# One unit of a query projection behind four pairs' scores, and one pair's exponentials ahead of two evictions

## The chip, the cores and the metric

The kernel runs on one core of one Trainium2 chip. The metric is the device time of one execution in microseconds (us), as the median of several runs. A core has five engines that run their own instruction queues, each in order, and meet only at semaphores: TensorE (PE; its weight loads are listed as PEld), VectorE (DVE), ScalarE (ACT), GpSimd (POOL) and SyncE (SP), which issues the DMA transfers.

## The reference

One decoder layer on eight sequences (batches) of 256 tokens of width 256, in float32: self-attention, cross-attention with a relational bias, and a feed-forward tree network, each followed by a residual and a layer norm. The change lies in the cross-attention:

```python
q = (queries @ Wq.T + bq).reshape(b, nq, H, D_K).transpose(0, 2, 1, 3)
k = (keys @ Wk.T + bk).reshape(b, nk, H, D_K).transpose(0, 2, 1, 3)
v = (values @ Wv.T + bv).reshape(b, nk, H, D_V).transpose(0, 2, 1, 3)
a = jnp.einsum('bhqd,bhkd->bhqk', q, k) / jnp.sqrt(jnp.float32(D_K))
mn = jax.nn.softmax(jnp.log(jnp.clip(g, 1e-06, None)) + a, axis=-1)
out = jnp.einsum('bhqk,bhkd->bqhd', mn, v).reshape(b, nq, H * D_V)
return out @ Wo.T + bo
```

There are 16 heads of width 64. `g` is a non-negative function of the boxes of two tokens, and the softmax with `log(g)` is computed as `exp(a - max)` times `g`, divided by its sum.

## The kernel before

The program is written by hand, one function per engine, with explicit semaphores; what an engine does is the order in which its function is written. A loop runs over the eight batches. For each batch the engines go through self-attention, the relational bias, and cross-attention; the feed-forward part stands behind all batches. The eighth batch (`last`) leaves out the work that prepares a next one.

Cross-attention goes by pairs of heads, eight pairs, in five rounds of two (`ROUNDS`). The pairs have index 0 to 7 in the code. The steps of a pair are: `scores2` on TensorE (line 648, PSUM tile psS, `kx` and `q_t` as operands), `maximum2` on VectorE (line 1038, `nmx`), `exponentials2` on ScalarE in two halves (line 1426, `ee`), `products2` on VectorE (line 1048, products with `g` and their sums, and a reciprocal, line 1052), `share` on GpSimd (line 1598, two instructions that multiply `ee` by the reciprocals), `transposes` on TensorE (line 507, tile psT), `take_probs` on ScalarE and VectorE, one half each (lines 1343 and 947, `pt`), and `values` on TensorE (line 533, tile psO). A round scores two pairs and carries on with the two pairs of the round before. The scores of a pair overwrite the PSUM bank of the pair two before it, so they wait until that pair's exponentials have been taken.

The queries of a batch are projected in four units, `XQ[0]` to `XQ[3]`, each for two pairs (`project`, line 370), and each is evicted from PSUM by ScalarE with bias and scale into `q_t` (`cross_queries`, line 1361, two instructions). `XQ[0]` comes ahead of the rounds. `XQ[1]` and `XQ[3]` use one PSUM bank and `XQ[2]` another, by the table `USES`. `XQ[3]` is first needed by the scores of index 4. In round 1 the bank of `XQ[2]` is taken by the key and value projection of the next batch (`kv`, line 381).

ScalarE also has side work for the next batch in this place: `distances` (line 1310, four `Abs` instructions a call into `feat`), in the code right behind the first round's `cross_queries`.

Of the kernel before, what the change touches and what calls it, by code (L numbers as in the profile page):

```python
# [59 lines left out]
def decoder(nc, a):  # L60

    with ExitStack() as ctx:
        def sb(name, shape, dt=F32):
            return ctx.enter_context(nc.sbuf_tensor(name, shape, dt))
# [10 lines left out]
        xwq = sb("xwq", [P, KD, E])  # L75
# [46 lines left out]
        xc_t = sb("xc_t", [P, KD, S])  # L122
# [102 lines left out]
        XQ = (25, 28, 29, 30)  # L225
# [12 lines left out]
        def taken(b, u):  # L238

            return through(b, u, RING[u])  # L240
# [113 lines left out]
        def _(pe):  # L354
            pe.wait_ge(s_gamma, 16 * 3)

            def use(b, u):

                before = [w for w in range(KV if isinstance(b, int) and b < 0 else 0, u) if BANK[w] == BANK[u]]
                if before:  # L360
                    pe.wait_ge(s_ring_a if RING[before[-1]] == "a" else s_ring_v, taken(b, before[-1]))
                return bank_of(u)

            def project(b, u, w, n, src):

                o = use(b, u)
                for cc in range(2):
                    c = 2 * n + cc
                    for k in range(KD):
                        mm = nc.tensor.matmul(o[:, cc * S:(cc + 1) * S], w[:, k, c * P:(c + 1) * P],  # L370
                                              src[:, k, :], start=(k == 0), stop=(k == KD - 1))
                mm.then_inc(s_ring, 1)
# [22 lines left out]
            def keys_t(b):  # L395

                pe.wait_ge(s_kd, b + 2)
                o = use(b, KT)
                for t in range(NT):
                    mm = nc.tensor.transpose(o[:, t * P:(t + 1) * P], kd[:, t, :], ident[:, :])  # L400
                mm.then_inc(s_ring, 1)
# [52 lines left out]
            def body(b, last):  # L454
# [35 lines left out]
                def transposes(p, first):  # L490
                    i = first + p
                    pe.wait_ge(s_pn, NT * (b * NPAIR + i) + 1)
                    if i == 0:
                        pe.wait_ge(s_ring_a, taken(b, XK[1]))
                    if i == CH:
                        pe.wait_ge(s_ring_v, taken(b, REL[7] + 1))
                    if i >= 1:
                        pe.wait_ge(s_pta, b * NPAIR + i)
                        pe.wait_ge(s_ptv, b * NPAIR + i)
                    for t in range(NT):  # L500
                        if t == 1:
                            pe.wait_ge(s_pn, NT * (b * NPAIR + i) + 2)
                        for hh in range(2):
                            for j in range(t + 1 if first == 0 else NT):
                                lo = (t + 2 * j) * P if j == 0 or first else 2 * P
                                src = ee[:, i % 4, t, hh, NULLS + j * P:NULLS + (j + 1) * P]
                                mm = nc.tensor.transpose(psT[:, hh, lo:lo + P], src, ident[:, :])  # L507
                    mm.then_inc(s_tr, 1)
# [125 lines left out]
                def scores2(p):  # L634
                    i = CH + p
                    if p == 0:
                        pe.wait_ge(s_ring_a, taken(b, XQ[0]))
                        pe.wait_ge(s_ring_v, taken(b, REL[6] + 1))
                    if p == 2:
                        pe.wait_ge(s_ring_a, taken(b, XQ[1]))  # L640
                    if p == 4:
                        pe.wait_ge(s_ring_a, taken(b, XQ[3]))
                    if p >= 2:
                        pe.wait_ge(s_exp, b * 4 * NPAIR + 4 * (i - 1))
                    for t in range(NT):
                        for hh in range(2):
                            rows = slice(hh * DH, (hh + 1) * DH)
                            mm = nc.tensor.matmul(psS[:, 2 * (i % 2) + hh, t * S:(t + 1) * S],  # L648
                                                  q_t[rows, p, t * P:(t + 1) * P], kx[rows, p, :], start=True, stop=True)
                    mm.then_inc(s_sc, 1)  # L650
# [5 lines left out]
                for r in range(ROUNDS):  # L656
                    if r < ROUNDS - 1:
                        scores2(2 * r)
                        scores2(2 * r + 1)
                    if r >= 1:  # L660
                        transposes(2 * r - 2, CH)
                    if r >= 2 and not last:
                        pe.wait_ge(s_ota, b * CH + 2 * r - 2)
                    if r == 0:
                        project(b, XQ[1], xwq, 1, xc_t)
                        project(b, XQ[2], xwq, 2, xc_t)
                    elif r == ROUNDS - 1:
                        if not last:
                            keys_t(b)
                            query_norms(b)  # L670
                        pe.wait_ge(s_ring_a, taken(b, XQ[3] if last else QRY[3]))
                        for c in range(3):
                            second_out(c)
                        if not last:
                            norms_t(b)
                    elif not last:
                        if r == 1:
                            kv(b)
                        else:
                            queries(b, 2 * r - 4)  # L680
                    if r >= 1:
                        transposes(2 * r - 1, CH)
                    if r == 0:
                        project(b, XQ[3], xwq, 3, xc_t)
                    elif r == ROUNDS - 1:
                        second_out(3)
                        second_out(4)
                        second_out(5)
                    elif not last:
                        if r == 1:  # L690
                            tokens_t(b)
                        else:
                            queries(b, 2 * r - 3)
                    if r >= 1:
                        values(2 * r - 2, CH)
                        values(2 * r - 1, CH)
# [33 lines left out]
            for b in range(NB - 1):  # L730
                body(b, False)
            body(NB - 1, True)


# [556 lines left out]
        def _(act):  # L1291
# [45 lines left out]
            def body(b, last):  # L1337
# [19 lines left out]
                def cross_queries(n):  # L1357
                    o = bank(b, XQ[n])
                    for cc in range(2):
                        c = 2 * n + cc  # L1360
                        step = nc.scalar.activation(q_t[:, c, :], o[:, cc * S:(cc + 1) * S], ACT.Identity,
                                                    bias=bq[:, c:c + 1], scale=1.0 / HEAD_SCALE)
                    step.then_inc(s_ring_a, 1)
# [71 lines left out]
                for r in range(ROUNDS):  # L1435
                    if r >= 2:
                        take_out(2 * r - 4)
                        take_out(2 * r - 3)
                    if r < ROUNDS - 1:
                        exponentials2(2 * r, 0)  # L1440
                    if r >= 1:
                        take_probs(CH + 2 * r - 2, 4 * P)
                    if r < ROUNDS - 1:
                        exponentials2(2 * r, 1)
                    if r == 0:
                        cross_queries(1)
                        cross_queries(2)
                    elif not last and r < ROUNDS - 1:
                        if r == 1:
                            kv(b)  # L1450
                        else:
                            queries(b, 2 * r - 4)
                    if not last and r == ROUNDS - 1:
                        keys_t(b)
                    if r >= 1:
                        take_probs(CH + 2 * r - 1, 4 * P)
                    if r < ROUNDS - 1:
                        exponentials2(2 * r + 1, 0)
                        exponentials2(2 * r + 1, 1)
                    if r == 0:  # L1460
                        cross_queries(3)
                    elif not last and r < ROUNDS - 1:
                        if r == 1:
                            tokens_t(b)
                        else:
                            queries(b, 2 * r - 3)
                    if not last:
                        if r == 0:
                            distances(b, 2)
                        if r == 1:  # L1470
                            distances(b, 3)
# [256 lines left out]
```

## Time and profile before

| | |
|---|---|
| median of 3 runs | 1155.57 us (1154.41 to 1156.15) |
| profiled execution, its own time | 1156.25 us |
| its span, first to last instruction | 1154.5 us |
| TensorE busy, share of the span | 1078.8 us, 93% |
| VectorE | 828.1 us, 72% |
| ScalarE | 649.4 us, 56% |
| GpSimd | 384.6 us, 33% |

A share is an average over the whole run, with stages of different limits in it. What an engine waits for in one stage is read from that stage: a row of the timeline gives the start of a group of instructions, how long they take, the line, and in brackets the idle time of the engine before them with what ended it. Neighbouring instructions of a kind are merged into one row ("x8"); a 32-bit matmul stands in the trace as two.

### The profile page before, as it was taken

Reading aid. Unit: us, or ns where it says so; the run is one execution under the profiler, and the core shown is the slowest. Engines: PE = TensorE matmul, PEld = TensorE weight load, DVE = VectorE, ACT = ScalarE, POOL = GpSimd, SP = SyncE. Lnnn points to the kernel's source line nnn. Section 1 sums busy time; section 2 is a strip of 40 time slices with the busy share of each in tenths; the row PEclk is TensorE's granted clock in tenths of the full one; section 3 lists DMA queues with packets and bytes.
Section 4 is the critical chain, followed back from the end, with each engine's and each line's share of the span. In section 5 each row is a group of like instructions: output and inputs, shape, how many; then the busy total and the mean of one; then the engine's idle time right before and its main releaser. Section 6 shows DMA issues by size and latency. Waiting matters only on the chain.

```text
span 1154.5 us, 19489 instructions
## 1 busy us (share of the span) xinstructions
PE 1078.8 (93%) x7089; PEld 793.4 (69%) x7105; DVE 828.1 (72%) x1940; ACT 649.4 (56%) x1554; POOL 384.6 (33%) x443
## 2 busy tenths in 40 slices
PE   5799999899999999999999899999997899999997
PEld 4577767776777677777767776777685466666665
DVE  5979878978887888779878978887888223343333
ACT  6875675767487658665675767477635212121210
POOL 0451453355245605551553355245505000000000
PEclk9799999999999999999999999999999899999999
DMA  8211000100010010001000100000040000000000
GB/s 285 66 35 52 11 1 19 32 11 1 21 31 11 1 51 11 1 2 50 11 1 20 33 11 1 28 15 1 2 151 1 1 1 0 19 1 19 1 19 19
DMA packets 14649, 30.05 MB, mean 26 GB/s; under 512 B 4762, under 2 KB 8346, under 8 KB 12954
## 3 DMA queue, kind: packets, MB, share of 16 engines
q1 hardware_dynamic: 14554, 28.80, 7.9%
q8 instruction: 57, 0.93, 0.3%
q14 instruction: 38, 0.31, 0.1%
HBM read 25.03 MB, written 3.77 MB: 25 GB/s over the span
## 4 chain that ended last, share of the span: by engine, by line
PE 58%; DVE 21%; ACT 12%; issue 7%; POOL 1%; DMA 1%; SPq 0%; another core or an unknown queue 0%; POOLq 0%; DVEq 0%; ACTq 0%
PE psO L533 8%; PE psS L758 8%; PE psO L370 7%; PE psO L783 7%; PE psT L507 7%; PE psO L549 7%; DVE g L953 4%; PE psS L648 4%; PE psO L542 4%; DVE ee L1048 3%; ACT ee L1378 3%; ACT ee L1426 2%; PE psS L444 2%; ACT feat L1315 2%; DVE xn L872 2%
## 5 line engine op out<-in xcount | busy, mean ns | idle before, releaser
L1598 POOL TENSOR_TENSOR ee<-ee,rec 128x512 f32<-128x512 f32 (+1 forms) x256 | 238.7, 943 | 183.7 <-DVE rec L1052 183.7
L507 PE MATMUL psT<-ident,ee 128*128 128x128 f32 x896 | 121.8, 276 | 24.8 <-ACT pt L1343 15.1
L1550 ACT ACTIVATE g<-psS,inb 128x512 f32<-128x512 f32 x64 | 43.7, 687 | 168.5 <-DVE g L1235 151.5
L1378 ACT ACTIVATE ee<-psS,sbias,q_r 128x130 f32<-128x130 f32 (+1 forms) x256 | 128.8, 528 | 16.7 <-DVE sbias L935 15.8
L1048 DVE CUSTOM_DVE_ANT_0 ee<-ee,g 128x256 f32<-128x256 f32 x256 | 117.7, 514 | 28.5 <-ACT ee L1426 28.0
L507 PEld LDWEIGHTS psT<-ident,ee 128*128 128x128 f32 x896 | 98.7, 141 | 55.0 <-issue 32.1
L1426 ACT ACTIVATE ee<-psS,nmx 128x256 f32<-128x256 f32 x256 | 104.2, 496 | 40.8 <-DVE nmx L1038 40.7
L533 PE MATMUL psO<-pt,v 128*64 128x256 f32 (+1 forms) x1024 | 116.5, 361 | 8.7 <-DVE pt L947 7.0
L1343 ACT ACTIVATE pt<-psT 128x512 f32<-128x512 f32 (+1 forms) x128 | 70.3, 549 | 93.8 <-PE psT L507 92.8
L758 PE MATMUL psS<-g,w_a 128*128 128x512 f32 x256 | 117.0, 600 | 0.8 <-ACT g L1540 0.8
L783 PE MATMUL psO<-w_b,g 128*128 128x256 f32 x512 | 115.6, 379 | 0.0
L533 PEld LDWEIGHTS psO<-pt,v 128*64 128x64 f32 x1024 | 67.6, 136 | 59.9 <-issue 22.9
L783 PEld LDWEIGHTS psO<-w_b,g 128*128 128x128 f32 x512 | 97.3, 190 | 16.1
L1598 POOL TENSOR_TENSOR pn<-ee,rec 128x4 f32<-128x4 f32 x128 | 71.5, 559 | 100.6 <-DVE rec L959 100.6
L1235 DVE TENSOR_SCALAR g<-psS,inb 128x512 bf16<-128x512 f32 x32 | 24.0, 751 | 108.0 <-PE psS L758 108.0
L947 DVE COPY pt<-psT 128x512 f32<-128x512 f32 (+1 forms) x128 | 78.9, 616 | 18.0 <-PE psT L507 18.0
L1571 POOL TENSOR_TENSOR g<-g,mhalf 128x4 f32<-128x4 f32 x4 | 4.0, 1007 | 242.4 <-DVE g L1266 242.4
L758 PEld LDWEIGHTS psS<-g,w_a 128*128 128x128 f32 x256 | 49.0, 193 | 49.7 <-issue 48.2
L1571 POOL TENSOR_TENSOR ln_r<-ln_v,mhalf 128x2 f32<-128x2 f32 x24 | 16.7, 696 | 197.9 <-DVE ln_v L824 197.9
L1038 DVE TENSOR_REDUCE nmx<-psS 128x4 f32<-128x1024 f32 x64 | 76.7, 1209 | 2.1 <-PE psS L648 2.1
L1249 DVE SCALAR_TENSOR_TENSOR g<-psT,inb,g 128x512 f32<-128x512 f32 x64 | 45.1, 747 | 40.2 <-PE psT L770 19.4
L648 PE MATMUL psS<-kx,q_t 64*128 64x256 f32 x512 | 63.8, 388 | 8.6 <-DVE g L953 8.6
(172 smaller groups left out, 2126.9 us busy)
## 6 DMA issues: line engine op xcount, KB each, us to landing
w_b<-lr_d SPq DMA_DIRECT2D x24, 192.0 KB
inb<-in_x SPq DMA_DIRECT2D x8, 256.0 KB, 2.7
inb<-in_x_t SPq DMA_DIRECT2D x8, 256.0 KB, 2.7
inb<-in_box_i SPq DMA_DIRECT2D x8, 256.0 KB, 3.4
inb<-in_ctx_t SPq DMA_DIRECT2D x8, 256.0 KB, 3.0
w_a<-in_w_in SPq DMA_DIRECT2D x1, 2048.0 KB, 8.9
w_b<-in_w SPq DMA_DIRECT2D x1, 2048.0 KB, 8.3
out<-g SPq DMA_DIRECT2D x16, 128.0 KB, 1.8
```

The costliest lines, as they stand in the source:

```text
L370: mm = nc.tensor.matmul(o[:, cc * S:(cc + 1) * S], w[:, k, c * P:(c + 1) * P], src[:, k, :], start=(k == 0), stop=(k == KD - 1))
L507: mm = nc.tensor.transpose(psT[:, hh, lo:lo + P], src, ident[:, :])
L533: mm = nc.tensor.matmul(o, lhs, rhs, start=(j == 0), stop=(j == NT - 1))
L549: mm = nc.tensor.matmul(o[:, t * D:(t + 1) * D], o_t[:, c, t * P:(t + 1) * P], w[:, c, :], start=(c == 0 and t == 0), stop=(c == CH - 1 an ...
L648: mm = nc.tensor.matmul(psS[:, 2 * (i % 2) + hh, t * S:(t + 1) * S], q_t[rows, p, t * P:(t + 1) * P], kx[rows, p, :], start=True, stop=True)
L758: mm = nc.tensor.matmul(psS[:, 2 * (u % 2) + c, :], w_in[:, k, w * P:(w + 1) * P], x_cols[n % 2][:, k, :], start=(k == 0), stop=(k == KD - 1))
L783: mm = nc.tensor.matmul(o, m_t[u % 2][:, c, t * P:(t + 1) * P], w_2[:, 2 * tree + c, :], start=first, stop=final)
L947: nc.vector.tensor_copy(pt[:, i % 2, 1, 0:n], psT[:, 1, 0:n]).then_inc(s_ptv, 1)
L1048: steps.append(nc.vector.tensor_tensor_reduce(e, e, g[:, t, 2 * p + hh, :], 1.0, 0.0, ALU.mult, ALU.add, psum_e[:, i, 2 * t + hh:2 * t + h ...
L1378: nc.scalar.activation(ee[:, p % 4, t, hh, 0:n], psS[:, 2 * (p % 2) + hh, lo:lo + n], ACT.Exp, bias=sbias[:, p, j:j + 1], scale=q_r[:, t, ...
L1426: nc.scalar.activation(ee[:, i % 4, t, hh, NULLS:NULLS + S], psS[:, 2 * (i % 2) + hh, t * S:(t + 1) * S], ACT.Exp, bias=nmx[:, i, 2 * t + ...
L1598: return nc.gpsimd.tensor_tensor(dst, ee[:, i % 4, t, :, lo:lo + n], rec[:, i, 2 * t:2 * t + 2].unsqueeze(2).broadcast_to([P, 2, n]), ALU. ...
```

## The change

Two steps are moved, and nothing is added or taken away. On TensorE the projection of `XQ[3]` goes from round 0 into round 1, behind the scores of index 2 and 3. On ScalarE the eviction of `XQ[2]` goes from ahead of the exponentials of index 1 to behind them.

```diff
@@ TensorE, rounds of cross-attention
                     if r < ROUNDS - 1:
                         scores2(2 * r)
                         scores2(2 * r + 1)
+                    if r == 1:
+                        project(b, XQ[3], xwq, 3, xc_t)
                     if r >= 1:
                         transposes(2 * r - 2, CH)
...
                     if r == 0:
-                        project(b, XQ[3], xwq, 3, xc_t)
+                        pass
                     elif r == ROUNDS - 1:
@@ ScalarE, rounds of cross-attention
                     if r == 0:
                         cross_queries(1)
-                        cross_queries(2)
                     elif not last and r < ROUNDS - 1:
...
                         exponentials2(2 * r + 1, 0)
                         exponentials2(2 * r + 1, 1)
                     if r == 0:
+                        cross_queries(2)
                         cross_queries(3)
```

TensorE's queue in one batch, from the scores of the first two pairs (`psS<-kx,q_t`, eight matmuls are two pairs) to the second transposes (`psT<-ident,ee`); `psO<-xc_t,xwq` are the units of the query projection, four matmuls each. Before:

```order
L648 MATMUL psS<-kx,q_t 128x256 x8
L370 MATMUL psO<-xc_t,xwq 128x256 x12
L648 MATMUL psS<-kx,q_t 128x256 x8
L507 MATMUL psT<-ident,ee 128x128 x8
L381 MATMUL psO<-wkv,inb 128x128 x4
L507 MATMUL psT<-ident,ee 128x128 x8
```

And of the changed kernel:

```order
L648 MATMUL psS<-kx,q_t 128x256 x8
L370 MATMUL psO<-xc_t,xwq 128x256 x8
L648 MATMUL psS<-kx,q_t 128x256 x8
L370 MATMUL psO<-xc_t,xwq 128x256 x4
L507 MATMUL psT<-ident,ee 128x128 x8
L381 MATMUL psO<-wkv,inb 128x128 x4
L507 MATMUL psT<-ident,ee 128x128 x8
```

The third of the three units that stood in one run of twelve matmuls now stands behind the second pair of scores, directly ahead of the first transposes. Everything behind that is in its old order.

ScalarE's queue in the same place, from the first pair's exponentials (`ee<-psS,nmx`, four are a pair) to the first copy of probabilities (`pt<-psT`); `q_t<-psO,vec` are the evictions of query units, two each, and `feat<-c_i,ncj` the distances. Before:

```order
L1426 ACTIVATE ee<-psS,nmx 128x256 x4
L1361 ACTIVATE q_t<-psO,vec 128x256 x4
L1426 ACTIVATE ee<-psS,nmx 128x256 x4
L1361 ACTIVATE q_t<-psO,vec 128x256 x2
L1310 ACTIVATE feat<-c_i,ncj 128x256 x4
L1426 ACTIVATE ee<-psS,nmx 128x256 x2
L1343 ACTIVATE pt<-psT 128x512
```

And of the changed kernel, whose lines stand two further down:

```order
L1428 ACTIVATE ee<-psS,nmx 128x256 x4
L1363 ACTIVATE q_t<-psO,vec 128x256 x2
L1428 ACTIVATE ee<-psS,nmx 128x256 x4
L1363 ACTIVATE q_t<-psO,vec 128x256 x4
L1312 ACTIVATE feat<-c_i,ncj 128x256 x4
L1428 ACTIVATE ee<-psS,nmx 128x256 x2
L1345 ACTIVATE pt<-psT 128x512
```

The second pair's exponentials moved up by one unit, and the evictions of the last two units now stand together behind them, still ahead of the distances and of the third pair's exponentials. The queues of VectorE, GpSimd and SyncE keep their order.

## Rows read from the trace of the kernel before

**Rows 1.** Waits of TensorE, whole run: engine, line, releaser: us in total, times, longest

```profile
PE psT L507 <- ACT pt L1343: 15.1, 10, 2.4
```

**Rows 2.** Chain that ended last, 317 to 337 us: start us, us, what

```profile
327.74 1.20 DVE nmx L1038
...
332.66 0.69 DVE pt L947
```

**Rows 3.** Timeline of TensorE, batch 2: start us, us, engine, line, instructions [idle before <-releaser]

```profile
319.66 5.45 PE L370 MATMUL psO<-xc_t,xwq 128*128 128x256 f32 x24
325.04 2.00 PE L648 MATMUL psS<-kx,q_t 64*128 64x256 f32 x16
326.96 1.09 PE L507 MATMUL psT<-ident,ee 128*128 128x128 f32 x8
327.89 1.06 PE L381 MATMUL psO<-wkv,inb 128*128 128x128 f32 x8
330.40 1.07 PE L507 MATMUL psT<-ident,ee 128*128 128x128 f32 x8 [1.45 <-ACT pt L1343]
```

**Rows 4.** Timeline of ScalarE, batch 2

```profile
321.72 0.86 ACT L1361 ACTIVATE q_t<-psO,vec 128x256 f32<-128x256 f32 x2
323.42 0.84 ACT L1361 ACTIVATE q_t<-psO,vec 128x256 f32<-128x256 f32 x2 [0.84 <-PE psO L370]
324.15 1.57 ACT L1426 ACTIVATE ee<-psS,nmx 128x256 f32<-128x256 f32 x4
325.57 0.87 ACT L1361 ACTIVATE q_t<-psO,vec 128x256 f32<-128x256 f32 x2
326.29 1.75 ACT L1310 ACTIVATE feat<-c_i,ncj 128x256 f32<-128x256 f32 x4
328.97 0.84 ACT L1426 ACTIVATE ee<-psS,nmx 128x256 f32<-128x256 f32 x2 [0.93 <-DVE nmx L1038]
...
333.90 1.73 ACT L1310 ACTIVATE feat<-c_i,ncj 128x256 f32<-128x256 f32 x4
335.49 0.86 ACT L1432 ACTIVATE o_t<-psO,vec 128x256 f32<-128x256 f32 x2
```

**Rows 5.** Timeline of VectorE, batch 2

```profile
323.99 0.18 DVE L1052 RECIPROCAL rec<-psum_e 128x4 f32<-128x4 f32 x1
325.75 0.82 DVE L1048 CUSTOM_DVE_ANT_0 ee<-ee,g 128x256 f32<-128x256 f32 x1 [1.58 <-ACT ee L1426]
...
327.74 1.19 DVE L1038 TENSOR_REDUCE nmx<-psS 128x4 f32<-128x1024 f32 x1
...
331.06 0.43 DVE L1048 CUSTOM_DVE_ANT_0 ee<-ee,g 128x256 f32<-128x256 f32 x1 [0.40 <-ACT ee L1426]
...
332.57 0.18 DVE L1052 RECIPROCAL rec<-psum_e 128x4 f32<-128x4 f32 x1
...
333.59 0.56 DVE L1048 CUSTOM_DVE_ANT_0 ee<-ee,g 128x256 f32<-128x256 f32 x1 [0.25 <-ACT ee L1426]
...
336.06 0.18 DVE L1052 RECIPROCAL rec<-psum_e 128x4 f32<-128x4 f32 x1
```

**Rows 6.** Timeline of GpSimd, batch 2, from 312 us and again from 333.87 us

```profile
324.25 2.04 POOL L1598 TENSOR_TENSOR ee<-ee,rec 128x512 f32<-128x512 f32 x2 [7.08 <-DVE rec L1052]
...
333.82 1.22 POOL L1598 TENSOR_TENSOR ee<-ee,rec 128x512 f32<-128x512 f32 x1
```

**Rows 7.** Timeline of all engines, batch 0

```profile
103.86 5.45 PE L370 MATMUL psO<-xc_t,xwq 128*128 128x256 f32 x24
...
106.33 0.86 ACT L1361 ACTIVATE q_t<-psO,vec 128x256 f32<-128x256 f32 x2
```

**Rows 8.** Timeline of all engines, last batch

```profile
857.59 5.45 PE L370 MATMUL psO<-xc_t,xwq 128*128 128x256 f32 x24
...
862.00 0.18 DVE L1052 RECIPROCAL rec<-psum_e 128x4 f32<-128x4 f32 x1
...
866.98 0.84 ACT L1426 ACTIVATE ee<-psS,nmx 128x256 f32<-128x256 f32 x2 [2.61 <-DVE nmx L1038]
```

## Prediction, made before the changed kernel was run

> **What bounds the kernel now.** I read the waits of TensorE first, since TensorE is the busiest engine. One wait is longest in total: the transposes of line 507 stand still for ScalarE's copy of the probabilities, 15.1 us in 10 pieces [rows 1]. In every one of the first seven batches one such piece of 1.45 us stands just behind the key/value projection, in the second batch of rows that the change touches; batch 2 (counted from 0) is shown, and the other six repeat it to a hundredth or two. So I read that stretch engine by engine, and the chain of work that ended last through it. Pairs of heads are counted from one here, and the units of the query projection are XQ[0] to XQ[3].
>
> In the chain [rows 2] the time runs from TensorE's projection into ScalarE's eviction of XQ[2], the exponentials of pair two, VectorE's products for pair two, its maxima for pair three (327.74 us), and then into the exponentials of pair three. The engines' own rows show the same. TensorE starts the three units at 319.66, is through with them at 325.04, scores pairs three and four until 326.96, transposes pair one, projects keys and values, and then idles 1.45 us until 330.40 [rows 3]. ScalarE idles 0.84 us until XQ[2] is there at 323.42, evicts it, and only then, at 324.15, begins pair two's exponentials. XQ[3]'s eviction follows at 325.57 and four distances at 326.29; then ScalarE idles 0.93 us for VectorE's maxima, and at 328.97 pair three begins [rows 4]. What comes behind that (copy of pair one's probabilities, then TensorE's waiting transposes) sits in ScalarE's queue behind the first two exponentials of pair three. So the start of those exponentials, 328.97, is the number to work out anew: whatever moves it moves TensorE's 330.40, because the work behind it follows in fixed order on all engines. ScalarE idles 0.93 us just before and VectorE 0.40 us just behind [rows 4, 5], so no engine carries a backlog over this point that would soak up a shift.
>
> **What the change removes on VectorE's side.** ScalarE takes pair two's exponentials directly after XQ[1]. XQ[1]'s eviction starts at 321.72; from one eviction to what follows takes 323.42 to 324.15, which is 0.73, so the exponentials start at 322.45 in place of 324.15, and end 1.57 later at 324.02 [rows 4]. VectorE is then just done with pair one: its reciprocal starts at 323.99 and the next instruction can start 0.09 later, at 324.08 (that is the step from a reciprocal at 332.57 to VectorE's next instruction at 332.66 [rows 2, 5]). Products of pair two thus start at 324.08 instead of 325.75, which is 1.67 earlier.
>
> They now collide with GpSimd, which scales pair one's probabilities from 324.25 on, in two instructions that take 2.04 together [rows 6]. The trace shows what such a collision costs. For pair three, with GpSimd not working, from the first product to the reciprocal takes 331.06 to 332.57, 1.51. For pair four, with one GpSimd instruction beside it, it takes 333.59 to 336.06, 2.47: 0.96 more, about one whole GpSimd instruction, and that instruction itself takes 1.22 [rows 5, 6]. With both GpSimd instructions beside pair two I therefore take 1.51 + 2 x 0.96 = 3.43; the other end is no collision, 1.51. The reciprocal falls at 327.51 (or 325.59), the maxima start 0.09 later and take 1.19, and ScalarE starts 0.04 behind them (327.74 + 1.19 to 328.97): VectorE would release pair three at 328.83 in the collided case and at 326.91 without. The Trainium skill, "SBUF — State Buffer", section "Who interferes with whom", says that a VectorE instruction with two SBUF inputs and a GpSimd instruction that reads SBUF exclude each other for whole instructions, the one that issues first winning; the row of pair four agrees with it, and by it the collided sum is the right one, while by a rule of shared bandwidth it would be shorter. Either way VectorE's release comes before 328.97, by 0.14 to 2.06.
>
> **What it adds on ScalarE's side.** XQ[3]'s projection now stands behind the scores of pairs three and four on TensorE, and its eviction still stands ahead of the four distances and of pair three on ScalarE. One unit takes a third of 319.66 to 325.04, 1.79. XQ[1] and XQ[2] end at 323.25; the 16 score matmuls take 325.04 to 326.96, 1.92, so XQ[3] begins at 325.17 and ends at 326.96, exactly where TensorE stood before: TensorE's total is the same, only the order is new [rows 3]. An eviction starts 0.17 behind its unit (323.42 against 323.25), so XQ[3]'s starts at 327.13. Before the change it started at 325.57. Behind it the distances start 0.72 later (325.57 to 326.29), 327.85, and what follows four distances starts 1.59 later (333.90 to 335.49), 329.44 [rows 4]. So ScalarE reaches pair three at 329.44, later than VectorE's release in both cases and **0.47 later than 328.97**. XQ[2]'s eviction moves behind pair two's exponentials at no cost: it needs to be out only before the key/value projection, which begins at 327.89, and is out at 324.7 (322.45 + 1.42 for the exponentials + 0.84).
>
> Transposes of pair two on TensorE move from 330.40 to 330.87, with their idle time from 1.45 to 1.92. The maxima for pair four are earlier than before, but nothing waits for them; products of pair three follow the exponentials and move by 0.47, as do the copy at 332.66 and the value matmuls behind it. Whether transposes of pair one suffer: they start at 326.96 and GpSimd's first half must be ready, which at a collision is 325.5 and the second 326.7, each ahead of its use.
>
> **One more wait on TensorE.** The scores of pair four need pair two's exponentials read out. They start half of 1.92 behind 323.25, at 324.21; the exponentials end at 324.02 and reach TensorE some 0.1 later, so it fits with 0.09 to spare. The bounds are 0 and 0.2 a batch; I take 0, as the sum fits. In batch 0 it does not fit: there ScalarE comes to XQ[1] at 106.33, 2.47 behind the start of the units at 103.86, against 2.06 in the other batches [rows 3, 4, 7]. Its exponentials end at 106.33 + 0.73 + 1.57 = 108.63, at TensorE 108.73, where the scores would start at 108.41: 0.32 more, so 0.79 in batch 0.
>
> **The last batch** has no distances and no key/value projection, so ScalarE is free at pair three and waits 2.61 us for the maxima until 866.98. There the change gains: products start 0.09 behind the reciprocal at 862.00, and with 3.43, 0.09, 1.19 and 0.04 the exponentials start at 866.84, a gain of 0.14. Without collision ScalarE's XQ[3] decides: 857.59 + 3.59 + 1.92 + 1.79 + 0.17 + 0.72 = 865.78, a gain of 1.20 [rows 8]. I take the collided 0.14, as the start at 324.08 lies ahead of GpSimd's 324.25 in the pattern of every batch.
>
> **The sum.** 0.79 + 6 x 0.47 - 0.14 = 3.47 us more. Bounds: 2.4 without collision in the last batch, and up to 4.9 with 0.2 more in each of seven batches for the scores of pair four. The profiled execution took 1156.25 us, 0.68 above the median of the runs, 1155.57; the span is 1154.5. 1156.25 + 3.47 = 1159.7 on its footing and **1159.0** on the median's, 0.3% slower.
>
> **Rivals.**
> *The late eviction is hidden (same).* The 0.47 could be made up behind the stall if something there waits for work that does not move. For it: TensorE waits many more times in a batch. Against it: the idle time of ScalarE and VectorE around the point, and a chain that leads from pair three's exponentials through the copy at 332.66 into the value matmuls [rows 2, 4, 5]. Time: only the last batch's 0.14 to 1.20 are left, 1154.4 to 1155.4.
> *ScalarE's wait goes as the edit's order suggests (faster).* Pair three then starts as VectorE releases it, at 328.83 or earlier: 0.14 to 2.06 a batch, the latter capped by the 1.45 that TensorE idles. Seven batches give 1.0 to 10.2, so 1145.4 to 1154.6, and 1150 in the middle. It decides at XQ[3]'s end on TensorE: that has to be 0.47 earlier, 326.49 instead of 326.96, which needs the two scored pairs and three units to take 0.47 less than the 7.30 that they take in the rows. Nothing shortens them.
> *VectorE's collision is dearer than I take it (slower still).* From 0.61 over the 3.43 on, VectorE and no more XQ[3] starts pair three. If each of the four products lost one GpSimd instruction (2 x 0.96 more, 5.35), release comes at 330.75, 1.78 late a batch: 7 x 1.78 + 0.3 for batch 0 + 1.8 in the last, so 1170. By the skill's rule GpSimd has only two instructions to lose, which bounds it at 3.43. More likely in between, with late scores of pair four: some 1161 to 1164.
>
> **How the numbers follow.** Forecast 0.64, hidden 0.18, faster 0.08, slower still 0.10. What a measurement of this kernel can tell from no change is about 0.2%, 2.3 us, so the line is at 1157.9. The forecast's own range, 1157.9 to 1160.5, lies above it almost wholly, with the third rival: 0.72 slower, 0.20 within, 0.08 faster. The range reaches from 1155.0, inside the hidden case, to 1161.5.
>
> **What the profile of the changed kernel will show.** In batch 2, counted from the scores of pair one at the same place: pair two's exponentials right behind XQ[1]'s eviction; products of pair two 1.7 earlier, with one or more of them near 1.2 us; ScalarE idle about 2.4 us ahead of XQ[3]'s eviction, ended by TensorE's projection and not by the maxima; no idle time for the maxima ahead of pair three in the first seven batches; TensorE's wait at the transposes of pair two near 1.92 instead of 1.45; in the last batch pair three's exponentials 0.14 or more earlier behind the reciprocal of pair one. I am wrong if XQ[3]'s eviction does not end last there, if that wait has shrunk, or if it has grown and the batches are no longer for it.

## The result, and the profile after it

The changed kernel takes 1166.42 us (median of 5 runs, 1165.38 to 1166.91) against 1155.99 before: 1.009 times as long, 95% interval 1.0078 to 1.0101. It is slower, as forecast, but by three times the forecast 3.5 us. The profiled execution's span is 1164.5 us, 10.0 more than before.

The waits of TensorE, with the same columns as [rows 1], first.

```profile
PE psT L507 <- ACT pt L1345: 18.6, 10, 2.0
...
PE psO L533 <- DVE pt L949: 3.0, 3, 1.0
```

The wait that the prediction watched has grown from 15.1 to 18.6 us, 3.5 us in all, and the wait of the value matmuls (line 533) for VectorE's copy fell from 7.0 to 3.0 us. Waits alone don't explain 10 us. TensorE's timeline in batch 2, from the two units of the projection to the scores of pairs five and six, answers to [rows 3]:

```profile
322.72 3.72 PE L370 MATMUL psO<-xc_t,xwq 128*128 128x256 f32 x16
326.37 2.00 PE L648 MATMUL psS<-kx,q_t 64*128 64x256 f32 x16
328.30 1.99 PE L370 MATMUL psO<-xc_t,xwq 128*128 128x256 f32 x8
330.13 1.04 PE L507 MATMUL psT<-ident,ee 128*128 128x128 f32 x8
331.00 1.06 PE L381 MATMUL psO<-wkv,inb 128*128 128x128 f32 x8
334.07 1.36 PE L507 MATMUL psT<-ident,ee 128*128 128x128 f32 x8 [2.01 <-ACT pt L1345]
335.22 1.06 PE L391 MATMUL psO<-ident,xn 128*128 128x128 f32 x4
336.21 2.86 PE L533 MATMUL psO<-pt,v 128*64 128x256 f32 x16
339.00 2.00 PE L648 MATMUL psS<-kx,q_t 64*128 64x256 f32 x16
```

Up to 331.00 this is the forecast order. The wait ahead of 334.07 is 2.01 us where 1.45 stood. What stands behind it is new: the eight transposes take 1.36 us and not 1.07, the four token transposes (line 391) 1.06 and not 0.60, the value matmuls 2.86 in one piece where they took 1.08 twice with a wait of 0.57 between. Before the change the same place read:

```profile
331.83 1.08 PE L533 MATMUL psO<-pt,v 128*64 128x256 f32 x8
333.48 1.08 PE L533 MATMUL psO<-pt,v 128*64 128x256 f32 x8 [0.57 <-DVE pt L947]
334.50 2.00 PE L648 MATMUL psS<-kx,q_t 64*128 64x256 f32 x16
```

The profile by stretches of time shows why; the third number from the right is the granted clock of TensorE, as a share of 2.4 GHz. First three stretches of 2 us of the changed kernel, then one of 10 us of the kernel before.

```profile
334.00:336.00 2.00, 1.93 (x12) 1.84 (x12) 1.26 (x7) 1.57 (x6) 0.00 (x0) 0.67 0.03 8
336.00:338.00 2.00, 2.00 (x12) 1.02 (x12) 1.42 (x5) 2.00 (x7) 1.50 (x2) 0.50 0.00 0
338.00:340.00 2.00, 2.00 (x20) 1.37 (x18) 1.97 (x9) 2.00 (x7) 0.54 (x1) 0.97 0.00 0
```

```profile
330.00:340.00 10.00, 9.03 (x69) 7.13 (x70) 9.04 (x29) 8.84 (x24) 4.26 (x4) 1.00 0.01 2
```

Behind the longer wait the clock stands at 0.50, 1.2 GHz, for about 3.4 us (2 us in the second stretch, and by their means 1.3 and 0.1 in the two beside it). In the kernel before it stays at 1.00 through the same work. From the transposes at 334.07 to the next scores at 339.00 it takes 4.93 us; before it took 4.10 (330.40 to 334.50). So the low clock costs 0.83 us a batch, and all seven batches have it (4.93 or 4.94 in each). It isn't this one execution alone: each of the five runs lists a mean granted clock of 0.978 or 0.979, and the profiled execution of the kernel before 0.988.

The other engines in the same stretch. ScalarE, for [rows 4]:

```profile
330.33 0.84 ACT L1363 ACTIVATE q_t<-psO,vec 128x256 f32<-128x256 f32 x2 [2.50 <-PE psO L370]
331.06 1.70 ACT L1312 ACTIVATE feat<-c_i,ncj 128x256 f32<-128x256 f32 x4
332.66 0.82 ACT L1428 ACTIVATE ee<-psS,nmx 128x256 f32<-128x256 f32 x2
```

VectorE, for [rows 5], and GpSimd, for [rows 6]:

```profile
327.15 0.41 DVE L1050 CUSTOM_DVE_ANT_0 ee<-ee,g 128x256 f32<-128x256 f32 x1
...
327.49 1.25 DVE L1050 CUSTOM_DVE_ANT_0 ee<-ee,g 128x256 f32<-128x256 f32 x1
...
328.68 1.25 DVE L1050 CUSTOM_DVE_ANT_0 ee<-ee,g 128x256 f32<-128x256 f32 x1
...
330.31 0.18 DVE L1054 RECIPROCAL rec<-psum_e 128x4 f32<-128x4 f32 x1
330.41 1.19 DVE L1040 TENSOR_REDUCE nmx<-psS 128x4 f32<-128x1024 f32 x1
```

```profile
327.32 2.33 POOL L1600 TENSOR_TENSOR ee<-ee,rec 128x512 f32<-128x512 f32 x2 [7.08 <-DVE rec L1054]
```

Pair three's exponentials start at 332.66 straight behind the distances, with no idle time; VectorE was done with their maxima at 331.60 (330.41 + 1.19). Two of the four products of pair two take 1.25 us, each held up by one of the two GpSimd instructions.

Batch 0 and the last batch on TensorE, for [rows 7, 8]:

```profile
103.70 3.72 PE L370 MATMUL psO<-xc_t,xwq 128*128 128x256 f32 x16
107.35 2.33 PE L648 MATMUL psS<-kx,q_t 64*128 64x256 f32 x16
...
115.38 1.13 PE L507 MATMUL psT<-ident,ee 128*128 128x128 f32 x8 [2.01 <-ACT pt L1345]
```

```profile
867.86 3.72 PE L370 MATMUL psO<-xc_t,xwq 128*128 128x256 f32 x16
...
878.26 1.07 PE L507 MATMUL psT<-ident,ee 128*128 128x128 f32 x8 [1.95 <-ACT pt L1345]
```

And the same transposes in batch 0 and the last batch before:

```profile
114.60 1.06 PE L507 MATMUL psT<-ident,ee 128*128 128x128 f32 x8 [1.45 <-ACT pt L1343]
...
868.41 1.07 PE L507 MATMUL psT<-ident,ee 128*128 128x128 f32 x8 [2.42 <-ACT pt L1343]
```

In batch 0 the second scores take 2.33 in place of 2.00, as those of pair four wait for pair two's exponentials. From the start of the units to the transposes of pair two it takes 11.68 there (10.74 before: 0.94 more), 11.35 in batch 2 (10.74: 0.61 more), and 10.40 in the last batch (10.82: 0.42 less). The sum closes: 0.94 + 6 x 0.61 + 7 x 0.83 - 0.42 = 10.0 us.

### The profile page after: what moved, and what is told of

Its sections match the earlier page's. It is cut to its first block, busy times and chain, and to the rows that moved or that the text cites. A ratio compares the mean times of both kernels' runs of the same rounds, so it can differ in the third digit from the quotient of the medians.

```text
span 1164.5 us, 19489 instructions
## 1 busy us (share of the span) xinstructions
PE 1088.3 (93%) x7089; PEld 799.5 (69%) x7105; DVE 836.5 (72%) x1940; ACT 649.6 (56%) x1554; POOL 386.2 (33%) x443
## 4 chain that ended last, share of the span: by engine, by line
PE 63%; DVE 17%; ACT 12%; issue 7%; POOL 1%; DMA 1%; SPq 0%; another core or an unknown queue 0%; POOLq 0%; DVEq 0%; ACTq 0%
PE psO L533 9%; PE psO L370 8%; PE psS L760 8%; PE psT L507 8%; PE psO L785 7%; PE psO L549 7%; PE psS L648 5%; DVE g L955 4%; PE psO L542 4%; ACT ee L1380 3%; PE psS L444 2%; ACT feat L1317 2%; DVE xn L874 2%; DVE feat L875 2%; ACT ee L1428 1%
## 5 line engine op out<-in xcount | busy, mean ns | idle before, releaser
L507 PE MATMUL psT<-ident,ee 128*128 128x128 f32 x896 | 124.2, 280 | 28.0 <-ACT pt L1345 18.6
L1050 DVE CUSTOM_DVE_ANT_0 ee<-ee,g 128x256 f32<-128x256 f32 x256 | 125.9, 546 | 25.8 <-ACT ee L1428 25.4
L507 PEld LDWEIGHTS psT<-ident,ee 128*128 128x128 f32 x896 | 101.1, 143 | 56.4 <-issue 44.4
L533 PE MATMUL psO<-pt,v 128*64 128x256 f32 (+1 forms) x1024 | 120.6, 373 | 4.7 <-DVE pt L949 3.0
L533 PEld LDWEIGHTS psO<-pt,v 128*64 128x64 f32 x1024 | 70.3, 142 | 58.4 <-ACT pt L1345 20.0
```

The source lines that it names most:

```text
L533: mm = nc.tensor.matmul(o, lhs, rhs, start=(j == 0), stop=(j == NT - 1))
L1050: steps.append(nc.vector.tensor_tensor_reduce(e, e, g[:, t, 2 * p + hh, :], 1.0, 0.0, ALU.mult, ALU.add, psum_e[:, i, 2 * t + hh:2 * t + h ...
```

## The experiments

Two theories were set against each other. The first: the late XQ[3] lengthens TensorE's wait, and behind the longer wait the chip grants the low clock; the change costs its lateness and then the clock. The rivals: the collision of VectorE with GpSimd that the earlier products bring, or lateness alone.

### ScalarE's part alone

```diff
@@ against the kernel before, ScalarE
                         cross_queries(1)
-                        cross_queries(2)
...
                     if r == 0:
+                        cross_queries(2)
                         cross_queries(3)
```

> ScalarE's part alone: the second pair's exponentials ahead of XQ[2]'s eviction, TensorE's order as before. Theory (the late XQ[3] lengthens TensorE's wait from 1.45 to 2.01 us in seven batches, and behind the longer wait the chip grants TensorE the low clock for a few us): XQ[3] ends as early as before, ScalarE is free in time, VectorE releases pair three about 0.4 us a batch earlier than before (as it does in the changed kernel), TensorE's wait falls to about 1.06 us, no low clock; about 1153 us. Rival (the earlier products of pair two, which collide with GpSimd, cost the time): the products collide here too, so the slowdown stays, about 1163 to 1167 us.

Measured: 1152.66 us (11 runs), 0.9976 of before, interval 0.9967 to 0.9984. ScalarE and then TensorE in batch 2:

```profile
324.26 0.84 ACT L1361 ACTIVATE q_t<-psO,vec 128x256 f32<-128x256 f32 x2 [0.37 <-PE psO L370]
...
327.68 0.84 ACT L1426 ACTIVATE ee<-psS,nmx 128x256 f32<-128x256 f32 x2 [1.00 <-DVE nmx L1038]
```

```profile
329.11 1.07 PE L507 MATMUL psT<-ident,ee 128*128 128x128 f32 x8 [1.04 <-ACT pt L1343]
```

XQ[3] is evicted at 324.26, and pair three waits for VectorE's maxima again, 1.00 us. TensorE's wait is 1.04. The collision is here as well (two of pair two's products take 1.25 us), and the kernel is faster than before, so the collision isn't what costs the time.

### TensorE's part alone

```diff
@@ against the kernel before, TensorE
+                    if r == 1:
+                        project(b, XQ[3], xwq, 3, xc_t)
                     if r >= 1:
                         transposes(2 * r - 2, CH)
...
                     if r == 0:
-                        project(b, XQ[3], xwq, 3, xc_t)
+                        pass
```

> TensorE's part alone: XQ[3] behind the scores of pairs three and four, ScalarE's order as before. Pair four's scores then wait for pair two's exponentials (end 325.72 in batch 2), some 1.6 us of idle time on TensorE, XQ[3] ends at 328.6, and pair three's exponentials start 2.1 us later than before. Theory: 2.1 us a batch of delay, and a low clock behind the second wait if a wait of about 1.9 us behind the key/value projection brings it: 1171 without and 1177 with it. Rival (collisions of VectorE and GpSimd cost the time, the late XQ[3] is hidden): near 1156, as the products start where they did before.

Measured: 1172.54 us (4 runs), 1.0154, interval 1.014 to 1.0169. TensorE in batch 2:

```profile
328.62 1.14 PE L648 MATMUL psS<-kx,q_t 64*128 64x256 f32 x8 [1.33 <-ACT ee L1428]
...
335.45 1.07 PE L507 MATMUL psT<-ident,ee 128*128 128x128 f32 x8 [2.01 <-ACT pt L1345]
...
336.91 3.56 PE L533 MATMUL psO<-pt,v 128*64 128x256 f32 x16
```

There are two waits now, 1.33 us in the scores of pair four and 2.01 us at the transposes. The late XQ[3] isn't hidden, which the rival asked for. The low clock stands behind the second wait in three of the seven batches (in batch 2 the value matmuls take 3.56 us); in the other four they take 1.08 twice, behind a wait of the same 2.01 us. The time lies between the two values that were given for it with and without the clock.

### The distances ahead of XQ[3]'s eviction

```diff
@@ against the changed kernel, ScalarE
                     if r == 0:
                         cross_queries(2)
+                        if not last:
+                            distances(b, 2)
                         cross_queries(3)
...
                     if not last:
-                        if r == 0:
-                            distances(b, 2)
                         if r == 1:
```

> The changed kernel with one move more: ScalarE takes the four distances between the evictions of XQ[2] and XQ[3], in its idle time of 2.5 us. Theory: XQ[3]'s eviction still starts late, but pair three follows it 0.73 us later and not 2.3; VectorE's maxima then release pair three, 0.4 us a batch earlier than in the kernel before, TensorE's wait is about 1.06 us, no low clock: about 1153 us. Rival (TensorE's new order or the collisions cost the time in themselves): 1163 or more.

Measured: 1151.88 us (5 runs), 0.9968, interval 0.9956 to 0.998. ScalarE and TensorE in batch 2:

```profile
326.49 0.84 ACT L1363 ACTIVATE q_t<-psO,vec 128x256 f32<-128x256 f32 x2 [0.91 <-PE psO L370]
327.78 0.84 ACT L1428 ACTIVATE ee<-psS,nmx 128x256 f32<-128x256 f32 x2 [0.46 <-DVE nmx L1040]
```

```profile
329.21 1.07 PE L507 MATMUL psT<-ident,ee 128*128 128x128 f32 x8 [0.99 <-ACT pt L1345]
```

The distances fill ScalarE's idle time, XQ[3] is evicted as late as the projection allows, and pair three still waits 0.46 us for VectorE and not for ScalarE. TensorE's wait is 0.99 us. With TensorE's new order and the collision (two products of 1.25 us) both left in, 14.5 us are gone against the changed kernel: the late eviction did the harm only through the distances queued behind it.

### TensorE's wait filled

```diff
@@ against the changed kernel, TensorE
                         if r == 1:
                             kv(b)
+                            tokens_t(b)
...
                         if r == 1:
-                            tokens_t(b)
+                            pass
@@ tokens_t
-                for k in range(KD):
+                for _ in range(1 if b < 0 else 3):
+                    for k in range(KD):
```

> The changed kernel, but the transposes of the next batch's tokens stand ahead of the transposes of pair two and are done three times over (12 transposes, 1.8 us), so TensorE works through most of its wait of 2.01 us, while ScalarE reaches pair three as late as in the changed kernel. Theory with the clock: the clock stays high, the delay of 0.61 us a batch stays: about 1160 us. Theory without the clock (the whole 1.44 us a batch is lateness of pair three and what waits for it): only the 0.6 us of token transposes leave the path, 1162 or more; and rows behind the wait stay at their doubled times.

Measured: 1159.89 us (7 runs), 1.0033, interval 1.0021 to 1.0045. TensorE in batch 2:

```profile
330.83 1.47 PE L392 MATMUL psO<-ident,xn 128*128 128x128 f32 x12
333.00 1.06 PE L508 MATMUL psT<-ident,ee 128*128 128x128 f32 x8 [0.70 <-issue]
334.11 1.08 PE L534 MATMUL psO<-pt,v 128*64 128x256 f32 x8
336.08 1.08 PE L534 MATMUL psO<-pt,v 128*64 128x256 f32 x8 [0.89 <-DVE pt L951]
337.10 2.00 PE L649 MATMUL psS<-kx,q_t 64*128 64x256 f32 x16
```

The twelve transposes stand in the wait, 0.70 us of it are left, and everything behind runs at its old durations. The transposes of pair two start 11.35 us behind the units (333.00 against 321.65), to the hundredth as in the changed kernel, and the scores 4.10 behind them (337.10), as in the kernel before. So the same lateness without the low clock costs 4 us and not 10.

### A longer wait in the old order

```diff
@@ against the kernel before, tiles
+        idle = sb("idle", [P, 4, S])
@@ ScalarE
                         if r == 0:
+                            for j in range(4):
+                                nc.scalar.activation(idle[:, j, :], c_i[:, :], ACT.Abs, bias=ncj[:, j:j + 1])
                             distances(b, 2)
```

> The kernel before, in its own order, with four more Abs instructions of ScalarE (into a tile that nothing reads) ahead of pair three's exponentials in seven batches. Pair three then starts at 329.63 instead of 328.97 in batch 2, 0.66 us later, and TensorE's wait is 2.1 us instead of 1.45, by lateness alone: no matmul is moved and products collide as before. Theory (the longer wait costs its own length and then the low clock): low clock for some 3 us behind it, 1.4 to 1.5 us a batch, about 1166 us. Rival (the moved work, not the wait, brings the low clock or the doubled rows): 0.66 us a batch, about 1160 us.

Measured: 1164.36 us (6 runs, 1161.99 to 1166.73), 1.0073, interval 1.006 to 1.0085. TensorE in batch 2, and then in batch 4:

```profile
333.46 1.06 PE L508 MATMUL psT<-ident,ee 128*128 128x128 f32 x8 [1.97 <-ACT pt L1344]
...
334.92 3.56 PE L534 MATMUL psO<-pt,v 128*64 128x256 f32 x16
338.40 2.00 PE L649 MATMUL psS<-kx,q_t 64*128 64x256 f32 x16
```

```profile
551.86 1.07 PE L508 MATMUL psT<-ident,ee 128*128 128x128 f32 x8 [1.97 <-ACT pt L1344]
...
554.94 1.08 PE L534 MATMUL psO<-pt,v 128*64 128x256 f32 x8 [0.57 <-DVE pt L948]
555.96 2.00 PE L649 MATMUL psS<-kx,q_t 64*128 64x256 f32 x16
```

Both batches wait 1.97 us. Behind the wait in batch 2 the value matmuls take 3.56 us, and the scores come 4.94 behind the transposes; in batch 4 they come after 4.10. In the profiled execution the first four of seven batches have the low clock, the last three not. TensorE's order and VectorE's products are those of the kernel before, so a longer wait alone can bring it, but a wait of this length doesn't bring it each time. The profiled execution stands between the two theories' values because four batches and not seven have it: 7 x 0.52 of wait and 4 x 0.84 of clock are 7.0 us, and it took 1162.99, 6.7 more than before. The six runs go by the clock as well: the slowest (1166.73) has the lowest mean granted clock, 0.977, and the two fastest (1161.99 and 1162.99) the highest, 0.982.

### A wait in between

The same edit with `range(3)`.

> As the run with four more Abs instructions, with three: pair three starts 0.26 us late and TensorE waits about 1.7 us, between the 1.45 of before and the 2.01 of the change. Theory: the cost is a step and not in proportion to the wait; if the step lies above 1.7, the clock stays high and the run takes 1157.5 us; if below, about 1163. Rival (cost in proportion to the wait, 1.44 us a batch for 0.56 of wait): 0.67 us a batch, about 1160.5 us.

Measured: 1157.16 us (11 runs), 1.001, interval 1.0001 to 1.0019. TensorE in batch 2:

```profile
330.38 1.06 PE L508 MATMUL psT<-ident,ee 128*128 128x128 f32 x8 [1.57 <-ACT pt L1344]
...
334.48 2.00 PE L649 MATMUL psS<-kx,q_t 64*128 64x256 f32 x16
```

The wait is 1.57 us (1.7 was expected), the clock is at 1.00 in all seven batches, and the scores come 4.10 behind the transposes. As the wait is only 0.12 us longer than before, the run's time can't tell the two apart: lateness alone makes 0.8 us in seven batches, the rival's proportion (1.44 us for 0.56) 2.2 us, and the interval leaves 0.1 to 2.2 us. The trace can: behind this wait nothing takes longer than before, so up to 1.57 us there is no cost in proportion beyond the wait itself. Between 1.57 and 1.95 us no run has a wait at these transposes.

### Pair three's maxima ahead of pair two's products

```diff
@@ against the changed kernel, VectorE
-                    if r < ROUNDS - 1:
+                    if r < ROUNDS - 1 and r != 1:
                         maximum2(2 * r)
...
+                    if r == 0:
+                        maximum2(2)
                     if r < ROUNDS - 1:
                         products2(2 * r + 1)
@@ ScalarE
                         exponentials2(2 * r, 1)
+                    if r == 1:
+                        cross_queries(3)
...
                         cross_queries(2)
-                        cross_queries(3)
+                        if not last:
+                            distances(b, 2)
...
-                        if r == 0:
-                            distances(b, 2)
```

> The changed kernel, with the earlier scores of pair three put to use: VectorE takes pair three's maxima ahead of pair two's products; ScalarE takes the distances behind XQ[2]'s eviction, then pair three's exponentials, and XQ[3]'s eviction behind them. Theory: pair three starts near 326.2 in the frame of batch 2 instead of 328.97; TensorE's transposes of pair two then wait for GpSimd's share of pair two and not for ScalarE, about 1 us earlier than before in all eight batches, no low clock: 1147 to 1149 us. Rival (VectorE's queue decides: pair two's products are late by the maxima put ahead of them): no better than the distances moved alone, 1152 us.

Measured: 1148.67 us (6 runs), 0.9935, interval 0.9922 to 0.9948, the fastest kernel of the study and faster than both. VectorE's maxima of pair three, and TensorE:

```profile
322.33 1.22 DVE L1040 TENSOR_REDUCE nmx<-psS 128x4 f32<-128x1024 f32 x1 [0.32 <-PE psS L648]
```

```profile
326.84 0.66 PE L507 MATMUL psT<-ident,ee 128*128 128x128 f32 x4
327.84 0.66 PE L507 MATMUL psT<-ident,ee 128*128 128x128 f32 x4 [0.34 <-POOL ee L1603]
```

The maxima start as soon as the earlier scores are there. Of TensorE's wait at pair two's transposes 0.34 us are left, in their middle, and GpSimd's share ends it. Only here does the order that the change gave TensorE seem to pay: with the distances moved it gave 1151.88 us and ScalarE's part alone, in TensorE's old order, 1152.66, with intervals that overlap. Scores that come early are worth something when VectorE and ScalarE take them early. What the maxima moved ahead would give in TensorE's old order was not run, so the share of that order in this gain is argued and not shown.

## Why the prediction was wrong

**Right.** The direction and its mechanism: XQ[3]'s late eviction with the four distances behind it takes the place of VectorE's maxima as what releases pair three. The experiment that moves the distances shows it. The collision came as forecast, with two products held up for one GpSimd instruction each. That is the exclusion which the Trainium skill, "SBUF — State Buffer", section "Who interferes with whom", states for a VectorE instruction with two SBUF inputs and a GpSimd instruction that reads SBUF; the trace agrees with it twice a batch (1.25 us in place of 0.42). Batch 0's extra wait was forecast at 0.32, and its scores are 0.33 longer.

**Oversized.** VectorE's side was worked out at 3.43 us for the collided products, start to reciprocal; it took 3.16 (327.15 to 330.31). One GpSimd instruction costs a product 0.83. The 0.96 that was read from pair four holds as well the 0.13 by which its first product was longer (0.56 and not 0.43, [rows 5]). In the first seven batches ScalarE came last at pair three, so the time doesn't feel these 0.27 us; in the last batch, where VectorE releases pair three, they are what makes the gain 0.42 and not 0.14.

**Undersized.** The lateness of pair three was put at 0.47 us and is 0.63 (332.66 - 322.72 = 9.94, against 9.31): the scores begin 0.06 and XQ[3]'s eviction 0.07 later than the spacing of matmuls in the old order gave (326.37 - 322.72 = 3.65 for 3.59, 330.33 - 328.30 = 2.03 for 1.96), and smaller steps are the rest. With 0.94 in batch 0 and a gain of 0.42 in place of 0.14 in the last batch, the terms that the sum had come to 4.2 us in place of 3.47.

**The step that failed.** It is the one that moved the transposes of pair two "from 330.40 to 330.87, with their idle time from 1.45 to 1.92", and let all behind them follow by the same amount. The idle time came (2.01), but the work behind it did not keep its durations: TensorE's clock fell to 1.2 GHz for 3.4 us, 0.83 us a batch, 5.8 us in all. No term, rival or bound of the prediction had the clock in it. The third rival, slower still, had a larger VectorE collision as its cause, and that did not happen; that its times, 1161 to 1170, hold the measured one is luck. The two runs with the wait filled and the wait lengthened take the two parts apart: lateness without the low clock costs 4 us, and a longer wait in TensorE's old order brings the low clock, in four batches of seven.

The Trainium skill, "TensorE: Matmul & The Clock Gate", section "HAM oscillation — how this bites in real kernels", describes a matmul loop that waits for DMA in every pass, for longer than the pass computes (some 2 us), and whose array starts slow again behind each wait. The changed kernel agrees in that each of its seven batches pays anew. It differs in that one wait of 2.01 us in a batch of 109 us was enough, and in that the work behind the wait starts at full clock: in batch 2 the fall comes some 0.6 us into it (334.7 against 334.07). Here the measurement decides.

## What to carry to other kernels

When an edit lengthens a wait of TensorE, read the granted clock behind the wait as well as the wait: here 0.6 us more of idle time cost 1.4. Before moving a producer later on one engine, look at what is queued behind its consumer on the other: four side instructions behind one eviction, and not the eviction, made it late, and they fitted in front of it. An earlier result helped here only in the run in which its reader's place in its own queue moved forward with it.

## What the runs showed of the hardware that was not expected

The low clock doesn't follow from the length of one wait alone. In the profiled executions it came with 2.01 us in seven of seven batches of the changed kernel and in three of seven with TensorE's part alone; with 1.97 in four of seven; with 1.57 in none of seven. The same transposes of the last batch wait 1.9 to 2.4 us in most of the kernels: the low clock came there with ScalarE's part alone (1.99 us), with the distances first (1.95) and with the wait in between (2.41), and it did not in the kernel before (2.42), in the changed kernel (1.95), with the wait filled (1.95) and with the longer wait (2.41). In the changed kernel the moment at which it falls drifts through the batches: the eight transposes behind the wait take 1.13 us in batch 0 (above), 1.36 in batch 2, and 1.79 in batch 6, some 0.1 us more from batch to batch, so ever more of them lie in the low stretch, although each batch does the same work behind the same wait. What else decides it these runs don't settle.
